# Fewer tiles as counts and more as gathers in the second edge pass of a graph network, with larger units and fewer turns

### What does this kernel compute?

```python
def _gin_conv(x, src, dst, W_a, b_a, W_b, b_b):
    agg = jax.ops.segment_sum(x[src], dst, num_segments=N)
    h = agg + x
    h = jax.nn.relu(h @ W_a + b_a)
    return h @ W_b + b_b
h = jax.nn.relu(_gin_conv(x, src, dst, W1, b1, W2, b2))   # pass gin1
out = _gin_conv(h, src, dst, W3, b3, W4, b4)              # pass gin2
...
for _ in range(K):                                        # passes gcn1, gcn2
    x = jax.ops.segment_sum(x[src] * norm, dst, num_segments=n)
...
```

### Which lines change?

For gin2 alone: 640 tiles in place of 832 are dense, in units of 40 in place of 32 tiles, and the loop makes 8 turns in place of 13. The dense part has thus 16 units in place of 26, and a matmul of it 480 columns in place of 384. The gathered part has (1664 - 640) / 16 = 64 halves in place of 52, eight per turn in place of four.

```diff
-DENSE = {"gin1": 416, "gin2": 832, "gcn1": DT, "gcn2": DT}
-UNIT = {"gin1": 32, "gin2": 32, "gcn1": 40, "gcn2": 40}
-NEAR_TURNS = {"gin1": 13, "gin2": 13, "gcn1": 13, "gcn2": 13}
+DENSE = {"gin1": 416, "gin2": 640, "gcn1": DT, "gcn2": DT}
+UNIT = {"gin1": 32, "gin2": 40, "gcn1": 40, "gcn2": 40}
+NEAR_TURNS = {"gin1": 13, "gin2": 8, "gcn1": 13, "gcn2": 13}
```

### Where does the old version spend its time?

How to read it: one execution, slowest core, us unless ns; L and a number is a source line. 1 busy time by engine, 2 the same in 40 slices (tenths; PEclk the granted TensorE clock), 3 DMA queues, 4 the chain that set the end, 5 groups by cost and what they waited for, 6 DMA issues and landing times.

```text
span 13659.9 us, 194095 instructions
## 1 busy us (share of the span) xinstructions
PE 8599.3 (63%) x46950; PEld 5789.7 (42%) x46950; DVE 7272.4 (53%) x21832; ACT 2040.9 (15%) x1668; POOL 9702.2 (71%) x10067
## 2 busy tenths in 40 slices
PE   5666679987878766666666666666666650023315
PEld 2333335554444445545445554545554540022315
DVE  5555522233333366666666666666666660344637
ACT  5666610000000011111111111111111110000000
POOL 7777747757767667777767777767777756777772
PEclk8888879999989877788877788878788775566657
DMA  4544535547767610000010000010000002122211
GB/s 124 150 144 147 150 85 149 149 105 204 217 179 215 184 17 13 13 13 13 13 16 13 13 13 13 13 16 13 13 13 13 13 10 42 37 53 58 58 41 44
DMA packets 1132780, 953.26 MB, mean 70 GB/s; under 512 B 309379, under 2 KB 1090597, under 8 KB 1132278
## 3 DMA queue, kind: packets, MB, share of 16 engines
q10 hardware_dynamic: 670128, 700.12, 16.8%
q0 software_dynamic: 319488, 184.66, 7.5%
q1 hardware_dynamic: 142790, 64.56, 2.1%
HBM read 741.49 MB, written 207.12 MB: 69 GB/s over the span
## 4 chain that ended last, share of the span: by engine, by line
POOL 61%; issue 22%; PE 7%; DVE 4%; ACT 2%; DVEq 1%; DMA 1%; ACTq 0%; SPq 0%; POOLq 0%
POOL work L802 61%; PE ps L910 2%; PE ps L925 2%; ACT nodes L1289 2%; DVEq L1740 1%; PE ps L898 1%; PE ps L1111 1%; PE ps L1028 0%; DVE big L1750 0%; DVE big L1823 0%; PE ps L991 0%; DVE nodes L1762 0%; PE ps L1122 0%; PE ps L1006 0%; PE ps L1139 0%
## 5 line engine op out<-in xcount | busy, mean ns | idle before, releaser
L802 POOL DMA_INDIRECT work<-tab_sp,nodes x4992 | 4724.0, 946 | 1736.1 <-issue 1519.7
L1006 PE MATMUL ps<-work 128*128 128x192 f32 x9984 | 2662.5, 410 | 1927.8 <-DVE work L1672 1859.9
L1006 PEld LDWEIGHTS ps<-work 128*128 128x128 f32 x9984 | 1984.7, 231 | 2504.1 <-issue 1467.9
L1921 DVE TENSOR_TENSOR work<-work,ps 128x192 f32 x4992 | 1745.8, 350 | 703.0 <-PE ps L1006 354.1
L802 POOL DMA_INDIRECT work<-tab_att,nodes x1664 | 1604.0, 964 | 627.1 <-issue 627.1
L991 PE MATMUL ps<-work,wk 128*32 128x144 f32 x10080 | 1759.4, 327 | 2.3 <-DVE work L1921 2.3
L925 PE MATMUL ps<-nodes,work 128*96 128x480 fp8e4 (+1 forms) x7644 | 1660.3, 372 | 64.4 <-DVEq L1872 58.9
L802 POOL DMA_INDIRECT work<-in_x,idx x1248 | 1305.5, 1046 | 416.6 <-issue 378.2
L1672 DVE TENSOR_TENSOR work<-work,ps 128x512 f32<-128x512 f32 x1248 | 855.6, 686 | 1361.3 <-DMA work<-tab_sp,nodes 1328.0
L1331 ACT ACTIVATE work<-zero 128x2496 f32<-128x2496 f32 x318 | 725.4, 2282 | 5462.4 <-PE ps L991 5459.4
L802 POOL DMA_INDIRECT work<-tab_gcn,nodes x1248 | 1193.8, 957 | 426.8 <-issue 379.5
(11 more groups left out here) (241 smaller groups left out, 6254.7 us busy)
## 6 DMA issues: line engine op xcount, KB each, us to landing
nodes<-counts_d ACTq DMA_DIRECT2D x468, 660.0 KB
counts_d<-nodes ACTq DMA_DIRECT2D x130, 1188.0 KB
nodes<-counts_d ACTq DMA_DIRECT2D x234, 528.0 KB
work<-tab_sp,nodes POOLq DMA_INDIRECT x4992, 2.3
work<-counts_d ACTq DMA_DIRECT2D x117, 528.0 KB
work<-edge_rows SPq DMA_DIRECT2D x112, 320.0 KB
edge_rows<-work ACTq DMA_DIRECT2D x104, 320.0 KB, 2.2
work<-tab_att,nodes POOLq DMA_INDIRECT x1664, 2.4
```

The source lines that it names most:

```text
L802: pool.indirect_dma_start(out=rows(p, r)[:, t, 0:ROW[p]], out_offset=None, in_=TABLE[p], in_offset=bass.IndirectOffsetOnAxis(ap=place, axi ...
L1006: last = nc.tensor.matmul(moment_place(t), u0[:, s % 2, t % SUB, :], vb[:, t % AHEAD, :, :].rearrange("p k j -> p (k j)"), start=True, sto ...
L1921: v.tensor_tensor(to, to, got, ALU.add).then_inc(mom_added.sem, 1)
```

### How long did it take before?

| | |
|---|---|
| time, median of 3 runs | 13661.09 us (13654.29 to 13661.23) |
| the profiled execution's own time | 13661.64 us |
| its span | 13659.9 us |
| mean granted TensorE clock | 0.794 |
| POOL busy | 9702.2 us (71%) |
| PE busy | 8599.3 us (63%) |
| DVE busy | 7272.4 us (53%) |
| ACT busy | 2040.9 us (15%) |
| POOL's share of the chain that ended last | 61%, and 22% issue |

### Faster or slower?

Slower: a run takes 1.7% more time than it did.

| | before | after |
|---|---|---|
| median | 13662.67 us (8 runs, 13654.29 to 13673.76) | 13898.23 us (8 runs, 13890.03 to 13903.98) |
| span of the profiled execution | 13659.9 us | 13897.2 us |
| first gather of gin2 to first gather of gcn1 | 1182.1 us | 1419.3 us |
| mean granted TensorE clock | 0.794 | 0.780 |

The changed kernel takes 235.6 us more, a ratio of 1.0171 with a 95% interval of 1.016 to 1.0182. The two spans differ by 237.3 us, and all of that lies in the changed pass: from its first gather to the first gather of the next pass it grows from 3075.9 - 1893.8 = 1182.1 us to 3316.5 - 1897.2 = 1419.3 us, by 237.2 us.

A forecast was written before the change was run, and what follows sets the result against it. The prediction took POOL's gathers to bound the changed pass, gin2, with PE's savings beside the path. Its terms summed as 13661 + 239.8 (gathers) - 8 (tail products) + 4 (last additions) = 13897 us, range 13870 to 13920.

The forecast's parts named there:

- What bounds the pass: In gin2, POOL's row of gathers sets the pass, 1.249 us a gather with no wait for another engine; PE is nearly as full.
- The price of a gather: In gin2, 192 tiles move from counts to gathers on POOL, which has no slack: 192 x 1.249 = +239.8 us.
- What PE is relieved of: In gin2, dense products fall from 927.6 to 729 us (3136 matmuls at 0.232 us); some 200 us less, beside the path.
- The clock: PE's clock may fall in gin2 as PE idles more; the ring of four halves should cover that.
- The tail: After gin2's last gather: one chunk of products left of three, 8 us less; last unit's additions 32 to 40 columns, 4 us more.
- The way to the other side: Rival: PE at 95% is gin2's true limit, POOL keeps its pace; pass shrinks by 200 us to 13460 us; chance faster 0.02.

### Why was the prediction right?

The change moves 192 of the pass's 1664 edge tiles from products with stored counts (dense tiles), which PE does, to gathers, which POOL issues one by one. It cost 235.6 us (13662.67 to 13898.23 us). The main cause is the number of gathers: 192 more at 1.25 us each. The changed kernel with 832 gathers in place of 1024, its turns, units and products kept, took 13653.1 us, where the kernel before, beside it, took 13654.9 us.

- **What bounds the pass.** The prediction said POOL, though PE was busy 95% of it and POOL only 76%. This was right, and the sign of it in the trace of before is a row of 722 gathers in 900 us with 0.944 us busy and 0.30 us of "issue" between them, and no releaser. Such a row, equal gaps and no releaser, was here that of a full engine, in spite of its busy share. With half of PE's products left out of the kernel before, 13653.7 us, the time did not move (13654.9 us beside it). The Trainium skill, page "Perfetto Trace Analysis", section "DMA Instruction — SWDGE (GPSIMD)", says that the profiled time of such a DMA ends when its descriptors are written and not when the data has moved. The trace agrees: the last gather's instruction lasted 0.94 us before the change, and its rows landed 5.89 us after its start. Nor did the load of the DMA engines set the spacing: they were 54% busy before, 37% after and 75% in the next pass, and POOL did 160, 161 and 2 x 81 gathers in 200 us. What fills the 0.30 us between two gathers the profile does not show.
- **The price of a gather.** Forecast were 192 x 1.249 = 239.8 us. From the first to the last gather of the pass it is 1295.6 us in place of 1054.6 us, 241.0 us more. That the whole came out within 2 us of the forecast is in part luck, as the eight runs of the kernel before alone spread over 19.5 us.
- **What PE is relieved of.** Forecast were some 200 us less of PE's work, beside the path. That it lies beside the path was right: PE now waits 348.2 us for gathered rows, and before it waited 52.9 us. The size was off: the products fell by 120 us only, from 927.6 to 807.8 us, as 3136 matmuls took 0.258 us each and not the 0.232 us taken from the next pass, where PE is 83% busy at a clock of 0.93, and here 74% at 0.82. The clock goes with the price: the same matmul of 480 columns took 0.241 us on average with 832 gathers (clock 0.90), 0.225 us with 1568 extra products (0.95) and 0.220 us with 1040 dense tiles (1.00). Left out of the forecast was that PE also sums the 192 more gathered tiles, 43.4 us (125.8 to 169.2 us), so that PE's work fell by 76 us in all. These errors cost the forecast nothing, for the same reason that the relief gained nothing.
- **The clock.** The prediction held that a lower clock would stay covered by the ring of four halves (buffers for 16 gathered tiles each, which POOL fills ahead of PE). POOL was indeed not held up: in 2000 to 3100 us it waited for PE not once. The changed kernel with 1568 more matmuls in the pass took 13895.7 us, at a clock of 0.95 in place of 0.82. That it is the depth of the ring that covers it was not tried.
- **The tail.** Behind the last gather, 8 us less were forecast for two chunks fewer (a chunk is some eleven of the 98 node blocks of a unit's products), and 4 us more for 40 in place of 32 additions of the last unit. The sum, -4 us, is close to the measured -5.0 us (37.6 to 32.6 us), but that is luck: both terms were mis-sized, and the errors nearly cancel. Up to the additions it is 5.5 us less and not 8 (22.3 to 16.8 us). In the chain of waits PE's products there fell by 5.9 us, from 5.23 + 3.80 + 3.38 = 12.4 us to 6.50 us: the one chunk that is left starts behind a wait, its first ten matmuls take 4.19 us where ten take 2.20 us at the full clock, and its matmuls are wider. The last rows landed 1.7 us sooner (5.89 to 4.23 us), and the rest, the sums of the gathered rows above all, grew by 2.1 us. The additions take 0.4 us more and not 4 (15.32 to 15.75 us). In the changed kernel eight of them come every 3.07 us,

```profile
3210.74 2.25 DVE L1823 TENSOR_TENSOR big<-big,ps 128x12 f32 x8 [1.09 <-issue]
3213.82 2.26 DVE L1823 TENSOR_TENSOR big<-big,ps 128x12 f32 x8 [0.82 <-DVE big L1823]
```

  while before, one batch of eight was cut in two by a gap:

```profile
2974.82 0.77 DVE L1823 TENSOR_TENSOR big<-big,ps 128x12 f32 x3 [0.82 <-DVE big L1823]
2978.37 1.36 DVE L1823 TENSOR_TENSOR big<-big,ps 128x12 f32 x5 [2.79 <-issue]
```

  The extra batch of 3.07 us was thus nearly paid by the gap of 2.79 us that is gone. What makes that gap was not tried.
- **The way to the other side.** The prediction named as the rival that PE at 95% is the true limit, which would give 13460 us, and gave all chances of a faster kernel 0.02. The run with half the products shows that PE was no limit. It was close to one, though: with 1040 dense tiles, 208 gathers fewer, the kernel took 13767.8 us, 112.8 us more than the kernel before beside it, with PE busy 200 us of 200 and POOL waiting 321.0 us for it. Of the three splits run, 832 dense tiles is the fastest, and each side of it is bound by another engine. What lies between them was not tried. An estimate: a tile made dense costs PE 159 / 208 = 0.76 us and spares POOL 1.25 us, and of PE's 95 us of idle time 51 us were filled with 1040 dense tiles; by these two prices the engines meet some 51 / 2.01 = 25 dense tiles above 832, for some 30 us less at best.

### What carries over to other kernels?

Where work is split between two engines, price a move of the split by the engine that receives it: count of items times spacing, if its row already has no gaps but a constant one without a releaser; what the giving engine saves then turns into waiting. Judge which engine is full by who waits for whom and not by busy shares: here 76% was full and 95% was not. When the two are that close, a large move in either direction can lose, as the two moves run here did (192 tiles one way, 208 the other); so estimate the balance point before moving.

### What did the runs show of the hardware?

- TensorE's granted clock was higher, by and large, the fuller the engine was. In this pass, over the runs, it was 1.00 with PE busy 200 us of 200, 0.98 with 190, 0.95 with 185, 0.90 with 166 and 0.82 with 148; with 136 it was 0.84 in one stretch and 0.81 in another, so the busy share alone does not give it. After a wait of several us the engine came back at the lower of its two levels, 1.2 GHz, and then rose. From the changed kernel's timeline, a chunk without a wait before it, and one after a wait of 6 us:

```profile
2503.71 2.40 PE L925 MATMUL ps<-nodes,work 128*128 128x480 fp8e4 x11
...
2515.03 1.02 PE L898 MATMUL ps<-work 128*64 128x12 f32 x8 [6.16 <-DMA work<-tab_h,idx]
2515.99 4.58 PE L925 MATMUL ps<-nodes,work 128*128 128x480 fp8e4 x11
```

  The same eleven matmuls take 2.40 us and 4.58 us. The granted clock was 1.00 from 2503.7 to 2508 us and 0.50 from 2515 to 2519 us. The Trainium skill, page "TensorE: Matmul & The Clock Gate", section "HAM oscillation — how this bites in real kernels", describes such a loop, in which the wait for a DMA sends the next products back to the slow clock. The trace agrees for the wait shown, of 6.16 us. Inside the pass this cost nothing, as the gathers set its pace: with 1568 more matmuls and a clock of 0.95 the time was the same. Behind the last gather it cost some 2 us by an estimate, the 4.19 us of the first ten matmuls less the 2.20 us that ten take at the full clock.
- The row length did not change the price of a gather of 128 rows. The 256-byte rows of gin2 have a median of 944 ns (shown in the section on the result), and the 128-byte rows of gcn1 and gcn2 the same:

```profile
L802 POOL DMA_INDIRECT work<-tab_gcn,nodes x1248: 940/944/4289, 3316.5 to 4961.9; - x179
```
- The profiled executions of three of the experiments were 25 to 31 us longer than their kernels' medians, and their gathers had a median of 947 ns in place of 944 ns. In the one with half the products, the gathers of all passes together took 9653.6 us in place of 9629.6 us before, 24.0 us more, and the span was 23.2 us longer (13683.1 and 13659.9 us). Why they were longer in those executions is open.
